# A token tower (attention and mixture of experts) on one core: the head of the program reordered, the low part of the relu outputs read from PSUM, the sum over the experts put on GpSimd

## The edit

1. **Low parts.** GpSimd's `low` and `hid` are gone. ACT now makes `hid_hi` from the PSUM bank with a slightly smaller scale and bias (`high`), PE subtracts it again in the same bank with one more matmul against a scaled negative identity (`take_high`), and ACT reads the bank a second time as `hid_lo` (`low`). Three banks take turns.
2. **Gather.** GpSimd sums the weighted experts: 8 to 4, 4 to 2, 2 to 1, and adds the residual. DVE keeps `weigh`, which now waits for the gather two blocks back.
3. **Head.** The suffix sum of the skip counts is made by 16 matmuls instead of a DVE scan; the first weights' split goes from GpSimd to ACT, leaving GpSimd the subtraction in four pieces; the b2 split works on 8 x 64 and its copy takes three DMAs; w1 and w2 load ahead of the early ids; the early one-hots move behind `key_part(1)`; `weights(3)` and `scores(3)` move forward.

```diff
-            sp.dma_start(ids_by_seq[:, :, 0:FIRST], ids_dram[:, 0:FIRST].partition_broadcast(P)).then_inc(loads["ids_early"], 16)
             sp.dma_start(w1_sb[:], w1g).then_inc(loads["w1"], 16)
...
+            def gather(n):
+                u, i = unit_of(n)
+                pool.wait_ge(s_prod, n + 1)
+                if n:
+                    pool.wait_ge(s_gather, n)
+                link(pool.tensor_tensor(half[:], prod[:, n % 2, 0:4], prod[:, n % 2, 4:8], ALU.add))
+                link(pool.tensor_tensor(half[:, 0:2], half[:, 0:2], half[:, 2:4], ALU.add))
+                last = pool.tensor_tensor(acc[:, i, :], half[:, 0], half[:, 1], ALU.add)
+                last.then_inc(s_gather, 1)
+                if i == SIZE[u] - 1:
...
+                    pool.tensor_tensor(fin_all[:, bs, :], acc[:, 0:SIZE[u]], h_all[:, bs, :], ALU.add).then_inc(s_fin, 1)
...
+            def w1_high():
...
+                act.mul(w1_sb[:], w1_sb[:], XSCALE).then_inc(s_w1h, 1)
+                act.wait_ge(s_w1h, 1)
+                act.copy(w1_hi[:], w1_sb[:]).then_inc(s_w1h, 1)
...
+                act.activation(hid_hi[:, k % 2, e, 0:m], bank[n % LBANKS][:, 0:m], ACT.Relu, bias=b1_down[:, e:e + 1],
+                               scale=KEEP * HSCALE / (XSCALE * XSCALE)).then_inc(s_high, 1)
+
+            def low(k, e):
+                n = EXPERTS * k + e
+                act.wait_ge(s_rest, n + 1)
...
+                act.activation(hid_lo[:, k % 2, e, 0:m], bank[n % LBANKS][:, 0:m], ACT.Relu, bias=b1_col[:, e:e + 1],
+                               scale=HSCALE / (XSCALE * XSCALE)).then_inc(s_hid, 1)
+
+            def hidden(k, e):
+                high(k, e)
+                if k or e:
+                    n = EXPERTS * k + e - 1
+                    low(n // EXPERTS, n % EXPERTS)
...
             def weigh(n):
...
+                if n >= 2:
+                    dve.wait_ge(s_gather, n - 1)
...
-                link(dve.tensor_tensor_scan(sk_suf[:, ::-1], skc[:, ::-1], skc[:, ::-1], 0.0, ALU.add, ALU.bypass))
-                dve.tensor_scalar(sk_flat[:], sk_suf[:, 1:1 + JBLK], flat, None, ALU.mult)
...
+                for d in range(ROWS):
+                    ins = mm(bank[1][:, 8:8 + ROWS - d], ones_b[:], skip_j[:, d:], start=d == 0, stop=d == ROWS - 1,
...
-                    pe_.wait_ge(s_hid, n - 1)
+                    pe_.wait_ge(s_hid, n + 1 - LBANKS)
...
+                if n:
+                    take_high(n - 1)
+
+            def take_high(n):
+                k, e = n // EXPERTS, n % EXPERTS
+                m = P * SIZE[k]
+                pe_.wait_ge(s_high, n + 1)
+                mm(bank[n % LBANKS][:, 0:m], minus_h[:], hid_hi[:, k % 2, e, 0:m], start=False, stop=True,
+                   skip_group_check=True).then_inc(s_rest, 1)
...
-            scores(1); embed(1); skip_turn(); attend(2, 4); turn(0); gate(0)
-            first_layer(0, 0); first_layer(0, 1); weights(2, 0, 2); embed(2); first_layer(0, 2)
-            attend(6, 4); first_layer(0, 3); first_layer(0, 4); first_layer(0, 5)
...
+            skip_scores(); scores(0); weights(1, 4, 8); scores(1); weights(3, 0, 4); embed(1); skip_turn()
+            weights(3, 4, 8); turn(0); gate(0); first_layer(0, 0); first_layer(0, 1); attend(2, 4)
+            first_layer(0, 2); weights(2, 0, 2); scores(2); first_layer(0, 3); weights(2, 2, 4); scores(3)
+            first_layer(0, 4); embed(2); first_layer(0, 5); attend(6, 4); first_layer(0, 6); turn(1); gate(1)
```

189 lines of the change are left out of this document (81 added, 108 removed).

## What the kernel has to compute

```python
# x: 2 sequences of 2048 token ids below 128; D = 64
h = token_W[x] * (x != 0) + pos_emb          # pos_emb: pe[row], zero for a PAD right after a SEP
h = h + attn(layernorm(h))
h = h + ffn(layernorm(h))

def attn(x):                                 # scores q.k + rel_bias, softmax over 2048 keys
    q, k, v = split(layernorm(x) * g + b @ qkv_w + qkv_b)
    rel_bias = bias_table[j - i + 2047]      # table of 1023 entries, so the index is clipped
    out = softmax(q @ k.T + rel_bias) * scale @ v
    return layernorm(out @ proj_w + proj_b) * g2 + b2

def ffn(x):                                  # 8 experts of 64 -> 128 -> 64, the best 2 weighted
    combine = one_hot(top2(x @ Wg + bg + bias)) * softmax(top2 values)
    hid = relu(x @ W1[e] + b1[e])
    y = hid @ W2[e] + b2[e]
    return sum_e(y * combine[:, e])
```

## Where the time went without the edit

| | us |
|---|---|
| median of 3 runs (146.29 to 149.72) | 147.24 |
| the profiled execution | 145.79 |
| its span, first to last instruction | 144.0 |
| PE / DVE busy in the span | 106.3 (74%) / 110.5 (77%) |
| POOL / ACT busy in the span | 72.7 (50%) / 61.0 (42%) |

### Profiler output for the unedited kernel

The page is one execution under the profiler, slowest core; times in us unless marked ns, Lnnn a source line. Parts: engine busy times, 40 slices in busy tenths (PEclk is TensorE's granted clock), DMA queues, the critical chain, the costliest instruction groups (busy, mean ns, idle before and its releaser), DMA issues.

```text
span 144.0 us, 2642 instructions
## 1 busy us (share of the span) xinstructions
PE 106.3 (74%) x952; PEld 59.9 (42%) x952; DVE 110.5 (77%) x323; ACT 61.0 (42%) x117; POOL 72.7 (50%) x90
## 2 busy tenths in 40 slices
PE   0369982698987499699859679299839939829980
PEld 0133731552763276326524346145421624517650
...
PEclk9999999555555555558999999956985775796555
...
DMA packets 5940, 3.91 MB, mean 27 GB/s; under 512 B 4675, under 2 KB 5031, under 8 KB 5928
## 3 DMA queue, kind: packets, MB, share of 16 engines
...
q10 hardware_dynamic: 510, 0.31, 1.0%
...
...
## 4 chain that ended last, share of the span: by engine, by line
DVE 48%; PE 37%; issue 7%; ACT 2%; DMA 2%; POOL 1%; ACTq 0%; DVEq 0%
DVE acc L839 7%; DVE prod L832 5%; PE bank L1114 4%; PE bank L1094 4%; PE bank L1022 3%; PE bank L1019 3%; PE bank L941 2%; DMA w_tok<-in_token_w_dram 2%; DVE xs L798 2%; PE bank L1109 2%; PE bank L1119 2%; PE bank L901 2%; DVE xn L643 2%; DVE xs L797 2%; DVE og L782 2%
## 5 line engine op out<-in xcount | busy, mean ns | idle before, releaser
L324 POOL TENSOR_TENSOR hid_lo<-hid,hid_hi 128x512 f16<-128x512 f32 (+1 forms) x38 | 40.9, 1090 | 22.1 <-ACT hid_hi L570 21.8
L570 ACT ACTIVATE hid<-bank,b_col 128x512 f32<-128x512 f32 (+1 forms) x40 | 25.7, 646 | 26.7 <-PE bank L1094 26.5
L570 ACT ACTIVATE hid_hi<-bank,b_col 128x512 f16<-128x512 f32 (+1 forms) x38 | 24.4, 643 | 0.0
L1094 PE MATMUL bank<-xT,w_hi 128*128 128x512 f16 (+1 forms) x40 | 18.4, 461 | 0.9 <-ACT hid_hi L570 0.8
L839 DVE TENSOR_REDUCE acc<-prod 128x64 f32<-128x512 f32 x18 | 18.5, 1030 | 0.4
L1094 PE MATMUL bank<-xT,w_lo 128*128 128x512 f16 (+1 forms) x40 | 18.6, 465 | 0.0
L832 DVE TENSOR_TENSOR prod<-bank,comb 128x512 f32<-128x512 f32 x18 | 12.4, 688 | 6.3 <-PE bank L1119 5.9
L1114 PE MATMUL bank<-w_hi,hid_hi 128*128 128x64 f16 x144 | 13.6, 212 | 1.7 <-DVE hid_lo L324 1.7
L1114 PEld LDWEIGHTS bank<-w_hi,hid_hi 128*128 128x128 f16 x144 | 11.2, 109 | 7.5 <-issue 5.5
L1114 PE MATMUL bank<-w_lo,hid_hi 128*128 128x64 f16 x144 | 13.6, 212 | 0.0
L1109 PE MATMUL bank<-b_k,ones_b 3*128 3x512 bf16 x18 | 8.6, 476 | 6.6 <-DVE prod L832 5.1
...
## 6 DMA issues: line engine op xcount, KB each, us to landing
...
```

What stands on the lines that cost most here:

```text
L324: return eng.tensor_tensor(hid_lo[:, k % 2, e, 0:m], hid[:, n % HSLOTS, 0:m], hid_hi[:, k % 2, e, 0:m], ALU.subtract)
L570: ins = act.activation(dst, bank[n % 2][:, 0:m], ACT.Relu, bias=b1_col[:, e:e + 1], scale=HSCALE / (XSCALE * XSCALE))
L1094: ins = mm(bank[n % 2][:, 0:m], w[:, HID * e:HID * (e + 1)], xT[:, k % 2, 0:m], start=part == 0, stop=part == 1)
```

## A guess before measuring

No engine was full; a PE-ACT-DVE-GpSimd chain bound the kernel up to turn(1), DVE from turn(2) to turn(3). Stage gains less 2.5 us for a clock relapse sum to -18.7: span 125.3, time 128.5, called 128; range 119 to 142.

## Measured

New time over old: 0.861, so faster.

| | before | changed |
|---|---|---|
| median of the runs | 147.09 us (4 runs, 146.29 to 149.72) | **126.36 us** (4 runs, 125.72 to 127.4) |
| ratio, 95% interval | | **0.861 (0.853 to 0.870)** |
| span of the profiled execution | 144.0 us | 123.9 us |
| mean granted TensorE clock | 0.74 | 0.92 |
| busy VectorE, GpSimd | 110.5, 72.7 us | 73.9, 57.6 us |

The changed kernel is 14% faster, 20.7 us. The forecast was 128.0 with a range of 119 to 142. In several experiments some executions lay 3 to 7 us above the others of the same kernel, at a lower granted clock; there the text compares the lower ones and gives their number.

The account below looks back on a forecast made before the run.

Parts of the forecast that it names:

- A: Stretch from the start to turn(1): 54.5 us instead of 60.1, 5.6 gained, with bounds of 9 and 2.
- C: Stretch from turn(2) to turn(3): 14.0 us, 5.5 less than before, with PE and DVE close.
- the relapse: Allowance of 2.5 us for one fall of the clock to its lower level between turn(1) and the last first layer.
- D: Stretch from turn(3) to turn(4): 12.5 us, 2.1 less than before.
- E: Stretch from turn(4) to the end of the last first-layer matmul: 14.2 us, 3.7 less than before.
- F: Stretch from the end of the last first-layer matmul to the span's end: 15.6 us, 3.0 less than before.
- The step on TensorE: PE's first layer and take_high per expert: 0.85 us; 0.65 with nothing lost, about 1.9 with no overlap.
- lock step: Rival: high, take, low and first layer do not overlap, about 0.35 us more on 32 steps; 139 us, chance 0.12.
- Clock falls back: Rival: PE's clock falls as often as before, low about 42% of the time from turn(1) on; 142 us, chance 0.24.
- B: Stretch from turn(1) to turn(2): 11.9 us, 1.3 less than before.
- GpSimd the bound: Rival: at 2.4 us a gather, DVE's weighings and the roots wait for GpSimd; 135 us, chance 0.06.
- Slower: Rival: clock low for over half the middle stages, about 144 us span, fully low 165; chance 0.10, half within 2%.

## Afterwards

### Why the prediction held, point by point

**The sum** was 128.5 for a measured 126.4. The errors went opposite ways: A and C together gave 3.3 us less than promised, the relapse that did not come 2.5 more, D, E and F 2.1 more. The span was 125.3 for 123.9; the other 0.7 us is the allowance from the span to the median, 3.2 in the forecast and 2.5 measured. The mechanism was as forecast: VectorE off the path behind the head, TensorE at the full clock from turn(2) to the last first layer. That the total came out this close is partly luck, since single terms were off by up to 2.5 us and cancelled.

**Head.** Row maxima 2.3 us earlier: they are (21.1 for 20.9), but the step that failed is the next one. The forecast freed VectorE from w1's low part on GpSimd and did not ask where that now stands: right behind the row maxima, where it held the sign change for 2.00 us. The split ended at 25.1, not 23.1. The term A, 54.5, was missed by 1.6, and the kernel with the subtraction moved has turn(1) at 54.66. Even there two errors meet: attend(2, 4) ends at 43.5 instead of 44, and the stretch from it to turn(1) takes 11.1 us instead of 10.5. The trace of before had shown the effect in the same words: I used it to explain the gain and not to ask what GpSimd would meet next.

**Early one-hots.** The forecast put most of the split's gain of 5 us (28.2 to 23.1) on them; they are worth about 0.5 at the first scores, because TensorE had the skip weights to do until 26.7. The forecast followed VectorE's queue and not TensorE's. Of the 3 us that I gave the way to scores(0) (27.5), 1.8 came (28.8), and 3.2 once the sign change was free (27.4 in that kernel): nearly the size, and partly for another reason.

**Dense matmuls bring the clock up.** Right: it rose at 33.4 (forecast near 32), attend(2, 4) ended at 44.8 (about 44), and moving 16 of the 24 matmuls behind attend(2, 4) cost 3 us. What I had not said is that it falls at 29.8, before this rise, and again from 43.5 to 50.3 and from 57.8 to about 60.5.

**The step on TensorE.** 0.85 us was a little low: the nine steps of C took 0.98 each, with a wait of 0.3 on every second step between second layers. The waits for a high part that the profile lists come to 1.8 us in all, against the 10 that I named as the sign of a lock step. But the sentence that without the wait it would be 6.8 us less was wrong. Without matmul and wait: 0.2 us less. Without the wait: 1.2 by the two lower executions. The forecast gave ScalarE 10.2 us a unit and TensorE 11.6 and took only the larger as the price; in fact they interlock. Where no second layer stands between, ScalarE's two reads set the step (1.15 us, at the start of C); elsewhere the two are even and each waits a little for the other.

**C, 15.7 instead of 14.0.** The mis-sized term. I priced nine steps at 7.7, four second layers at 4.5 and embed, attend and gate at 1.8. By TensorE's timeline the steps took 8.8 (0.8 of it one wait for ScalarE's first high part, behind the transposes), the second layers 4.2, the rest with the transposes 2.1, and 0.6 was the wait for VectorE's stretched cast and subtraction ahead of turn(3), which the forecast put at nothing. With the full clock and no handshake at all C was still 15.25. D and E came out 1.0 and 0.7 us better, at the full clock.

**Sum on GpSimd.** 0.735 + 0.462 + 0.326 us with gaps, 1.7 for a block (forecast 1.6, bounds 1.3 and 2.4), hidden but for the last blocks (VectorE's next-to-last weighing waits 0.8 for it) and the 0.6 us of stretching at the end of C. Otherwise as said; its worth was not stated apart, and 2 us is less than a reader of the earlier trace rows with its 18.5 us of reductions would expect. The rule of the Trainium skill that I cited against it (GPSIMD Engine Reference, section 4.1) holds in kind: GpSimd's three additions take 1.52 us where VectorE's one reduction takes 1.03. It did not matter where GpSimd had nothing else to do, and moving the sum back cost 2 us.

**F** was 15.2 for 15.6, by two errors: the look-up took 3.0 us, twice my price for the full clock, and the clock was the full one from the second layers on. The price of 1.4 was already twice the 0.7 us of look_up(0), for 48 matmuls instead of 24; but a matmul of look_up(1) takes 0.062 us and one of look_up(0) 0.029. In look_up(1) threes of matmuls over 128 rows take turns with threes over a single row, each three 0.19 us (114.13, 114.32, 114.50 and so on). Why that is slower no run here shows.

**The rivals.** *Clock falls back*: not in the changed kernel from 60.5 us to its last second layer; but it is near. Leaving out 40 matmuls brought it down in D (0.72), and kernels with small moves have it in B and F (0.74 and 0.75), in some of their executions more than in others. Its share of time at the lower level before, 42%, comes to 40% from the earlier trace rows, which changes nothing. *Lock step*: its 1.9 us per step is what two banks give (1.96). The argument against it, three banks, was the whole case. Its price of 139 assumed 0.35 us per step; the real one is 154.7. *GpSimd the bound*: at 2.5 us a sum 130.8, not 135, since only the last four sums show. *Slower*: reached, at 154.7 against 145.9, by the version with two banks.
